# Plain sums of two tiles in one product, unrolled gathers, and half of the key one-hots on ScalarE

**Profiler page.** How to read it: one execution, slowest core, us unless ns; L and a number is a source line. 1 busy time by engine, 2 the same in 40 slices (tenths; PEclk the granted TensorE clock), 3 DMA queues, 4 the chain that set the end, 5 groups by cost and what they waited for, 6 DMA issues and landing times.

```text
span 1252.9 us, 66321 instructions
## 1 busy us (share of the span) xinstructions
PE 1083.1 (86%) x26578; PEld 970.2 (77%) x26579; DVE 1104.4 (88%) x2018; ACT 309.3 (25%) x878; POOL 618.5 (49%) x642
## 2 busy tenths in 40 slices
PE   1888888677799999999999986999999999999974
PEld 1656565466688899999989975888998988998873
DVE  8899999754899999999999984999999999999963
ACT  0677667500111111121112111111111111111111
POOL 0000000000677777777777730777777777777710
PEclk9898999877899999999999995999999999999985
DMA  2222222211233233223223311232223322333300
GB/s 67 77 91 88 91 91 90 94 37 63 57 78 74 71 78 81 71 73 83 73 71 79 80 38 49 60 79 76 71 72 82 76 71 71 86 72 71 78 7 7
DMA packets 74219, 88.51 MB, mean 71 GB/s; under 512 B 17639, under 2 KB 58656, under 8 KB 74144
## 3 DMA queue, kind: packets, MB, share of 16 engines
q1 hardware_dynamic: 53728, 82.13, 21.4%
q0 software_dynamic: 20416, 5.27, 4.8%
HBM read 72.73 MB, written 14.60 MB: 70 GB/s over the span
## 4 chain that ended last, share of the span: by engine, by line
PE 66%; issue 4%; DVE 3%; ACT 0%; DVEq 0%
PE psum L1018 40%; PE psum L1035 13%; PE psum L1040 4%; PE psum L1050 4%; PE psum L1155 2%; PE psum L1067 1%; PE psum L1060 1%; PE psum L1052 1%; DVE arena L741 1%; PE psum L945 0%; DVE arena L720 0%; DVE arena L715 0%; DVE arena L909 0%; DVEq L667 0%; PE psum L952 0%
## 5 line engine op out<-in xcount | busy, mean ns | idle before, releaser
L428 POOL DMA_INDIRECT arena<-table_dram,arena x638 | 618.2, 969 | 578.5 <-DVE arena L679 362.7
L1018 PE MATMUL psum<-rings,arena 128*128 128x208 bf16 (+1 forms) x5916 | 531.8, 250 | 11.1 <-DVE arena L687 5.8
L1018 PEld LDWEIGHTS psum<-rings,arena 128*128 128x128 bf16 x5916 | 504.5, 98 | 25.2 <-issue 12.8
L715 DVE TENSOR_TENSOR arena<-psum,arena 128x416 f32<-128x416 f32 x522 | 263.2, 558 | 26.1 <-PE psum L1018 21.8
L720 DVE TENSOR_REDUCE arena<-arena 128x128 f32<-128x1664 f32 x116 | 231.3, 1994 | 4.0
L1035 PE MATMUL psum<-arena 128*32 128x24 f32 x12992 | 171.4, 193 | 16.5 <-DVE arena L741 6.1
L741 DVE TENSOR_TENSOR arena<-arena,psum 128x1344 f32<-128x1344 f32 x116 | 179.0, 1543 | 4.9 <-ACT psum L472 2.5
L1035 PEld LDWEIGHTS psum<-arena 128*32 128x32 f32 x12992 | 144.3, 109 | 35.7 <-issue 26.4
L456 ACT ACTIVATE arena<-psum 128x416 f32 x272 | 146.9, 540 | 61.8 <-ACT arena L456 37.4
L490 ACT ACTIVATE arena<-psum 84x16 f32<-84x16 f32 x116 | 20.9, 181 | 448.6 <-PE psum L1060 448.6
L478 ACT ACTIVATE arena<-psum 128x420 f32<-128x420 f32 x116 | 60.5, 521 | 273.2 <-PE psum L1040 273.2
(11 more groups left out here) (152 smaller groups left out, 779.7 us busy)
## 6 DMA issues: line engine op xcount, KB each, us to landing
arena<-hidden_dram SPq DMA_DIRECT2D x116, 224.0 KB, 2.5
arena<-keys_dram SPq DMA_DIRECT2D x58, 288.0 KB
arena<-keys_dram SPq DMA_DIRECT2D x58, 256.0 KB
hidden_dram<-fresh SPq DMA_DIRECT2D x68, 192.0 KB, 1.9
arena<-table_dram,arena POOLq DMA_INDIRECT x638
edges_sb<-in_edge_t SPq DMA_DIRECT2D x68, 78.0 KB
table_dram<-rings SPq DMA_DIRECT2D x4, 200.0 KB, 1.9
fresh<-in_dst SPq DMA_DIRECT2D x1, 408.0 KB
```

The lines of the kernel that those rows point to most:

```text
L428: pool.indirect_dma_start(out=xsrc[r][:, j, :], out_offset=None, in_=rows[ph], in_offset=bass.IndirectOffsetOnAxis(ap=idx[r][:, j:j + 1], ...
L715: nc.vector.tensor_tensor(picked[:, j:j + m, :, :], pick_bank[j // 2][:, 0:m * LOWS * FEAT].rearrange("p (j b f) -> p j f b", j=m, f=FEAT) ...
L1018: last = mm(pick_bank[j // 2][:, at:at + (t1 - t0) * FEAT], key_hot[s][:, a * EC + j * P:a * EC + (j + 1) * P], parts[:, k, t0:t1, :], sta ...
```

**Starting point.**

| what | value |
|---|---|
| time, median of 3 runs | 1253.48 us (1253.03 to 1255.92) |
| the profiled execution | 1254.72 us |
| its span, first to last instruction | 1252.9 us |
| PE busy, PEld busy | 1083.1 us (86%), 970.2 us (77%) |
| DVE busy | 1104.4 us (88%) |
| ACT busy | 309.3 us (25%) |
| POOL busy | 618.5 us (49%) |
| first loop, second loop | about 318 to 758 us, about 784 to 1227 us |

**Task.**

```python
w = jax.nn.relu(edgefeats @ fnet_w1 + fnet_b1) @ fnet_w2 + fnet_b2
W = w.reshape(-1, nc, nc)                       # one 16x16 matrix for each edge
for _ in range(NREPEATS):                       # 2
    xj = hx[edge_src]                           # a row of 16 for each edge
    m = jnp.einsum('ei,eio->eo', xj, W)
    agg = jax.ops.segment_sum(m, edge_dst, num_segments=n_nodes)
    agg = agg * inv_deg[:, None]
    hx = _gru_cell(agg, hx, gru_w_ih, gru_w_hh, gru_b_ih, gru_b_hh)
```

**Change tried.** Four edits, all in the two repeats.

1. `window_sums`: the plain sums take two tiles in one product. The weights were already 32 wide (tiles j and j+1); now both tiles' window columns go through them, 12 columns in place of 6, and 7 products stand where there were 14. Half of each 32 by 12 result belongs to no one. `b2_rows` gets a second plane, and `slot_sums` multiplies twice, once for the even tiles and once for the odd, each over 42 columns where there was one product over 84.
2. `gather`: POOL's loop is written out for all 58 chunks, so that row numbers are read straight from `gidx`. `idx`, `take_idx` and `idx_ready` are gone; POOL waits for `summed` alone.
3. `make_key_hot` on DVE makes the first half of the table alone.
4. `make_high_hot` on ACT makes the second half: |p + 128 - key| into `key_far`, then relu(1 - that), each over 1024 or 1152 columns, at the head of ACT's step, two chunks ahead. `pick` waits for both halves, and SP's `load_keys` also for `key_far_made` before it writes over a row.

```diff
-                for j in range(CH):
-                    q, at = j % 4, TW + j * WIN
-                    last = mm(sum_bank[q * 32:(q + 1) * 32, at:at + WIN], xsrc_rows[r][:, j * FEAT:(j + 2) * FEAT],
-                              window[s][:, j * WIN:(j + 1) * WIN], start=True, stop=True, tile_position=(0, 32 * q))
+                for j in range(0, CH, 2):
+                    q, at = j // 2 % 4, TW + j * WIN
+                    last = mm(sum_bank[q * 32:(q + 1) * 32, at:at + 2 * WIN], xsrc_rows[r][:, j * FEAT:(j + 2) * FEAT],
+                              window[s][:, j * WIN:(j + 2) * WIN], start=True, stop=True, tile_position=(0, 32 * q))
...
-                mm(slot_bank[0:32, 0:SLOTS], b2_rows[:, :], sums_sb[s][:, TW:TW + SLOTS], start=False, stop=True,
-                   tile_position=(0, 0), skip_group_check=True).then_inc(slotted, 1)
+                for e in range(2):
+                    last = mm(to[:, e, :, :], b2_rows[:, e, :], plain[:, e, :, :], start=False, stop=True,
+                              tile_position=(0, 0), skip_group_check=True)
+                last.then_inc(slotted, 1)
...
             def pick(g, c, s):
                 pe.wait_ge(key_hot_ready, c + (1 + g * CHUNKS))
+                pe.wait_ge(high_hot_ready, c + (1 + g * CHUNKS))
...
+                        for c in range(CHUNKS):
+                            if c >= 4:
+                                pool.wait_ge(summed, c - 3 + g * CHUNKS)
                             pool.sem_inc(gather_turn, 1)
-                            for j in range(POOL_T[s]):
+                            for j in range(POOL_T[c % 2]):
+                                t = c * CH + j
...
-                                    in_offset=bass.IndirectOffsetOnAxis(ap=idx[r][:, j:j + 1], axis=0)
+                                    in_offset=bass.IndirectOffsetOnAxis(ap=gidx[:, t:t + 1], axis=0)
...
-                for a in range(KEYS):
-                    last = nc.vector.tensor_scalar(key_hot[s][:, a * EC:a * EC + w], key_row[r][:, 0:w], keys[:, a:a + 1], None, ALU.is_equal)
-                last.then_inc(key_hot_ready, 1)
+                nc.vector.tensor_scalar(key_hot[s][:, 0:w], key_row[r][:, 0:w], keys[:, 0:1], None, ALU.is_equal).then_inc(key_hot_ready, 1)
...
+            def make_high_hot(g, c, s, r, n):
+                w = (CH - POOL_T[s]) * P
+                act.wait_ge(key_row_in[r], (n + g * SLOT_USES[r]) * 16)
+                if later(c, 2):
+                    act.wait_ge(high_hot_ready, c + (g * CHUNKS - 1))
+                nc.scalar.activation(key_far[s][:, 0:w], key_row[r][:, 0:w], ACT.Abs, bias=keys[:, 1:2], scale=-1.0).then_inc(key_far_made, 1)
+                act.wait_ge(key_far_made, c + (1 + g * CHUNKS))
+                if later(c, 2):
+                    act.wait_ge(pick_done, pairs_until(g, c) - PAIRS)
+                nc.scalar.activation(key_hot[s][:, EC:EC + w], key_far[s][:, 0:w], ACT.Relu,
+                                     bias=ones[:, 0:1], scale=-1.0).then_inc(high_hot_ready, 1)
...
                         def step(c, s, r, n):
+                            if within(c, 2):
+                                make_high_hot(g, c + 2, s, (r + 2) % 4, n + (r + 2) // 4)
                             if later(c, 2):
                                 copy_slots(g, c - 2, s)
```

More of the change, by code:

```diff
@@ L77, in gnn_kernel @@
         key_row = [carve(EC // 2).bitcast(f16) for s in range(4)]
+        key_far = [carve(EC // 2).bitcast(f16) for s in range(2)]
         key_hot = [carve(KEYS * EC // 2).bitcast(bf16) for s in range(2)]
         picked = carve(PE_MAX * FEAT * LOWS).rearrange("p (j f b) -> p j f b", f=FEAT, b=LOWS)
-        xsrc_rows = [carve((CH + 1) * FEAT) for s in range(4)]
+        xsrc_rows = [carve(CH * FEAT) for s in range(4)]
         xsrc = [row.rearrange("p (j f) -> p j f", f=FEAT) for row in xsrc_rows]
@@ L89, in gnn_kernel @@
         x1 = carve(NT * FEAT).rearrange("p (t f) -> p t f", f=FEAT)
-        idx = [carve(POOL_MAX).bitcast(i32) for s in range(4)]
         wide = carve(ACCW)
@@ L226, in gnn_kernel @@
         key_row_in = [sem(f"key_row_in{s}") for s in range(4)]
+        key_far_made = sem("key_far_made")
         key_hot_ready = sem("key_hot_ready")
+        high_hot_ready = sem("high_hot_ready")
         hidden_in = [sem(f"hidden_in{s}") for s in range(4)]
@@ L674, in add_placed @@
                 nc.vector.tensor_tensor(nodes, nodes, place_bank[0:FEAT, SPAN:2 * SPAN], ALU.add).then_inc(added, 1)
[L676 to L679, removed]
             def make_key_hot(g, c, s, r, n):
@@ L830, in step @@
                                 add_placed(g, c - 3, 1 - s, window_first(c - 3))
-                            if within(c, 3):
-                                take_idx(g, c + 3, (r + 3) % 4, n + (r + 3) // 4)
                             widen(g, c, s, r, n)
@@ L841, in _ @@
                         if g == 0:
-                            for row in xsrc_rows:
-                                nc.vector.memset(row[:, CH * FEAT:], 0.0)
-                            for c in range(3):
-                                take_idx(0, c, c, 1)
                             make_low(0, 0)
@@ L857, in _ @@
                         if g == 0:
-                            for c in range(3):
-                                dve.wait_ge(gathered[0][c], SLOT_USES[c] * 16 * POOL_T[c % 2])
-                                take_idx(1, c, c, 1)
                             make_key_hot(1, 0, 0, 0, 1)
@@ L1187 @@
     w2_four[:, :, :, 0:FEAT] = flat("L1_gnn_fnet_w2", (HIDDEN, 4, 4, FEAT)).transpose(1, 0, 2, 3)
-    b2_four = np.zeros((4, 32, 32), np.float32)
+    b2_four = np.zeros((4, 2, FEAT, 2, 32), np.float32)
     fold = np.zeros((4, 32, FEAT), np.float32)
     for q in range(4):
-        b2_four[q, 0:FEAT, 0:FEAT] = flat("L1_gnn_fnet_b2", (FEAT, FEAT))
+        for e in range(2):
+            b2_four[q, e, :, e, 0:FEAT] = flat("L1_gnn_fnet_b2", (FEAT, FEAT))
         fold[q, 0:FEAT, :] = np.eye(FEAT)
```

28 lines of the change are left out of this document (16 added, 12 removed).

**Forecast.** PE was taken as the bound at 7.33 us a chunk, DVE and POOL close under it. From 1254.7 us, 25.5 for PE and 1.5 for the loop starts gave 1227.7, so 1227 against the median; range 1208 to 1246.

**After the run.** The kernel now needs 2.6% less time.

The changed kernel takes 1224.45 us (median of 4 runs, 1221.95 to 1227.3). The kernel before, on the same chip, took 1254.7 us (median of 4 runs, 1253.03 to 1259.6). The ratio is 0.974, with a 95% interval of 0.971 to 0.978: faster. The forecast was 1227. The profiled execution took 1227.3 us with a span of 1225.5 us, 27.4 us less than the span before.

A forecast was written before the change was run, and what follows sets the result against it.

The forecast's parts named there:

- DVE at 7.19 us: First loop: DVE's work a chunk, taken as 98.5% of the 7.30 us pace, close under PE's bound.
- DVE would stop the pace at minus 0.11: First loop: without relief, DVE's 7.19 us would limit PE's saving of 0.22 us a chunk to 0.11.
- The sign that DVE would wait for the picks in both loops: Sign of being right: DVE waits for L1018's successor in both loops, some 5% of the time.
- One gain, not two: Both loops: PE's saving and DVE's relief count once; DVE's relief alone gives nothing but lets PE's 0.22 us count.
- Net minus 0.22: PE, each chunk: -0.22 sums, -0.05 stall, +0.05 doubled product; bounds +0.01 and -0.40 us, times 116 giving -25.5 us.
- The sums' execution: PE's plain sums: half of 28 instructions go, minus 0.22 us of 0.44 a chunk; at least about 0.11.
- The stall: PE's 0.10 us "issue" piece in the plain sums: half taken to go, minus 0.05 us a chunk; at most 0.18.
- The doubled product: PE's `fnet_b2` product done twice over half the columns: plus 0.05 us a chunk, between nothing and 0.12.
- Start of the loops: Before each loop's first pick: less DVE work saves 1 us in the first loop and 0.5 in the second.
- the rival that ended slower: POOL's unrolled gathers lengthen through strided row numbers or instruction fetching; at 1.40 us a gather, 1296 us; chance 0.10.
- The floor of 7.03: POOL's gathers: 5.5 a chunk at 1.279 us each, a least pace of 7.03 us a chunk.
- Only execution is saved: Rival on PE: stalls stay, half the sums worth 0.11, doubled product costs 0.05 us a chunk: 1245 us; chance 0.18.

The follow-up runs named there:

- act_alone: The kernel before with only the second half of the key one-hots moved to ScalarE (edits 3 and 4): 1255.97 us, ratio 1.000.
- sums_alone: The kernel before with only the paired plain sums and the doubled fnet_b2 product (edit 1): 1234.11 us, ratio 0.982.
- sums_act: The changed kernel with the gathers back in their loop and row numbers copied by DVE again: 1227.17 us, ratio 0.973.
- no_plain: The changed kernel without the plain sums' products on PE: 1197.54 us, ratio 0.951.
- the woven sums: The changed kernel with the 56 window products cut into four groups behind the pick's last four tiles: 1320.33 us, ratio 1.048.

**Why the prediction was right, and where it was not.**

**The bound.** The prediction had PE as the bound and DVE at 7.19 us close under it in the first loop. PE was right in both loops (`act_alone`: DVE's relief gives nothing). In the first loop DVE was no step behind: with PE shortened and DVE as before, the pace did not move at all (7.32, `sums_alone`). The step that failed is 98.5% x 7.30 = 7.19, which took the small gaps between DVE's instructions for room, and with it the sentence that DVE would stop the pace at minus 0.11: it stopped it at nothing. The sign that DVE would wait for the picks in both loops, some 5% of the time, came in the second alone (5.7 us of 100). For the whole change this cost the forecast nothing, since DVE's relief of half a microsecond was more than needed.

**One gain, not two.** Shown: 0.982 for the sums, 1.000 for the passes, 0.973 for both. In the second loop the sums needed no relief of DVE (7.08 us a chunk alone).

**Plain sums and the doubled product.** Net minus 0.22 was forecast, minus 0.20 measured in both loops, but with other terms, and that their misses nearly cancel is luck. The sums' execution, forecast 0.22, is worth 0.11, the difference between 1.29 and 1.18 us without gathers: the 0.44 us read for 28 instructions still held stall that the chain does not name. The stall, forecast 0.05, is worth about 0.10 (from 0.72 to 0.62 us, the rest of 2.01 and 1.80). The doubled product, plus 0.05, was 0.00 to 0.01, so that the columns and not the number decided there. And the wait of `pick`, put at nothing because no row of PE would be added, does add one (L1019), for about 0.04 us a chunk.

**What the sum did not have.** 0.20 x 116 is 23.2 us, and the loops gave 28.4. The 5 us between lie in the long pieces of the first and last chunks of the loops, 12.9 us before and 7.6 after. The prediction took its prices from the middle of the loops and spoke of no such pieces. Why they shrank is not shown.

**Start of the loops.** Minus 1 and minus 0.5 were forecast. In the first loop the first pick starts 3.53 us after DVE clears a bank for the loop (315.64), where it was 4.28 us after the same step (314.59): minus 0.75, but the step itself came 1.05 us later, so that nothing is left. In the second loop nothing went (25.33 and 25.49 us between the marks): its first one-hots are made right behind the first loop, far ahead of the pick, and were never on the path. That term was misplaced. Together, minus 27.0 was forecast for loops and starts; the span shrank by 27.4. So close a total is partly luck: the starts and the middle of the loops gave 3.8 us less than forecast, and the long pieces gave 5 that were not in the sum.

**ACT.** Its passes were in time, as forecast, with 1.28 us a chunk left, and a third pass changed nothing. Only the window copy behind them is now and then late for DVE (L474, 2.6 us of 100 in the first loop), which has room for it there. The size of a pass was low: 1.03 and 1.14 us from the earlier trace rows, with 0.04 added, and 1.17 and 1.24 in the first two of the first loop. The Trainium skill, ScalarE: Activation LUTs, section What ACT_TABLE_LOAD costs, gives 280 ns and 0.833 ns a column, which is an estimated 1.13 and 1.24 us; the trace agrees with it, to 0.04 us or better. The two passes of an average chunk come to an estimated 2.4 us by that formula, not the prediction's 2.5, and the trace has 1.19 and 1.20. The rule of the same page of the Trainium skill against such work on ScalarE (section Rules for kernel authors) did not decide, as ACT had the time.

**POOL.** Unrolled gathers are no slower (966 ns against 974 in the earlier trace rows), so the rival that ended slower had no ground. They are not needed either: `sums_act` has the whole gain without them. The floor of 7.03 was taken too literally; `no_plain` ran at 6.82 and 6.87.

**Only execution is saved.** This rival had the price of the sums' execution right, 0.11, from the chunk of the earlier trace rows, one without gathers. It missed on the rest: the stall did not stay whole (0.72 to 0.62), and the doubled product cost nothing. The Trainium skill, Runtime: NRT & Kernel Launch, section Instruction fetch mechanics, has fetching hidden behind the issue rate. No run here shows whether PE's pieces are fetching; that PE idles in straight-line code for no semaphore, and does so beside gathers, they do show.

**What to carry to other kernels.**

When two engines are both above 96% busy in a loop, take each of them as the bound until an experiment frees one of them alone: the last few per cent may be gaps between instructions that no other work can fill. Here neither relief was worth anything in the first loop without the other. An engine with long waits, such as ACT, is a place for work that would be a bad bargain by its price alone, and a third, idle pass in the same place tells how much room is left. Before a price is read from one short stretch, look at what every engine does in it: the chunk of the earlier trace rows was short because POOL was done. And before work is moved into the middle of another stage, follow who waits for that stage's end: the woven sums lost 4.8% to a circle that the order alone did not show.

**What the runs showed that was not expected.**

One gather less in each chunk took 24 us off, though nobody waited for a gather: PE's 63 window and plain products take 1.18 us in a chunk without "issue" pieces and 1.79 in one with them. What differs is whether POOL gathers beside them, and nearly all of PE's pauses there begin at one of two times after a gather's start. A third less DMA traffic did nothing (1223.88 us). What in a gather makes PE pause is open. It is some 0.6 us in nearly each of 116 chunks, about 70 us of PE's time; how much of it a kernel could win is not shown, as DVE (95.6 of 100 busy) and POOL (6.9 us a chunk) stand close behind. A rearrangement that keeps the gathers out of PE's short products was not tried.
